# Second parts of weight pieces one tile behind the first, gather rows on VectorE, 17 down products per tile

### What is the reference?

```python
h = _L0_tok_ref(x, L0_tok_weight, L0_tok_proj)
h = h + _L0_attn_ref(_layernorm(h, axis=-1), ...)
h = h + _L0_ffn_ref(_layernorm(h, axis=-1), ...)
# inside _L0_ffn_ref: H = 256, I = 704, E = 8, TOP_K = 2
logits = x @ router_w.T
probs = softmax(logits)
top_w, top_idx = top_k(probs, 2)
g = einsum('th,eih->tei', x, gate_w)
u = einsum('th,eih->tei', x, up_w)
h = silu(g) * u
y = einsum('tei,ehi,te->th', h, down_w, w_te)
```

### What does the change do?

- A weight piece's second part (GpSimd) is made one step after its first part (ScalarE); the pieces are dealt to the steps anew, the next expert's first piece being scaled and rounded one step before its group.
- The row numbers of a gather are copied to their buffer by VectorE and no longer by GpSimd; the first two are copied when the sorting ends.
- The last chunk of the inner dimension holds only 64 new rows, whose weights stand twice, in both halves of the partitions. The second part of those 64 rows of h is now put in the other 64 partitions of the first part, and the chunk's third product is left out: 17 down matmuls per tile and not 18. For this ScalarE rounds the second half in two instructions, VectorE subtracts it in two, and ScalarE copies part of the last weight piece of each expert over its staged values, so that their second part becomes zero.

```diff
 
         def split_in(s):
 
-            return (0, 1) if s == 0 else (s + 1,) if s < PIECES - 1 else ()
+            return (1, 2) if s == 0 else (s + 2,) if s < PIECES - 2 else ()
 
         def run_tiles(step, eng, experts):
 
...
 
                 wait(eng, xeT_ps, at.i - 1)
                 wait(eng, w_slot, at.i - 1)
-                eng.tensor_copy(tok_idx[:, at.u:at.u + 1], tok_of[:, bass.ds(at.i, 1)]).then_inc(tidx, 1)
                 waits_apart(eng, (tok_sb, 1), (tidx, at.i + 1))
                 eng.indirect_dma_start(
                     out=xe[:, at.u, :], out_offset=None, in_=xs,
...
                 if at is not None and after is not None:
                     fetch(after)
                 if prep is not None:
-                    for n in split_in(s):
+                    for n in split_in(s - 1) if s > 0 else (0,):
                         second_weights(*prep, n)
                 if prev is not None:
                     scatter(prev)
...
                 mm.then_inc(gu_ps, 1)
 
             def narrow(at, e):
+                eng.wait_ge(lo_rows, at.i + 1)
                 eng.wait_ge(lo_sb, 2 * at.i + 2)
                 wait(eng, y_sb, at.i)
                 for half in range(2):
...
                         for v in range(2):
                             eng.lower_ap(parts[c][v])
                     for c in range(3):
-                        for h_part, w_part in ((h_hi, 0), (h_hi, 1), (h_lo, 0)):
+                        both = half == 1 and c == 2
+                        for h_part, w_part in ((h_hi, 0), (h_hi, 1)) if both else ((h_hi, 0), (h_hi, 1), (h_lo, 0)):
                             mm = eng.matmul(bank[6][:, 0:D], h_part[:, half, c * P:(c + 1) * P],
                                             parts[c][w_part],
                                             start=(half == 0 and c == 0 and h_part is h_hi and w_part == 0),
-                                            stop=(half == 1 and c == 2 and h_part is h_lo))
+                                            stop=(both and w_part == 1))
                 mm.then_inc(y_ps, 1)
 
             def expert_of(at):
...
             def first_part(r, e, n):
                 waits_apart(eng, (hashed, 5), (scaled_sb, PIECES * r + n + 1))
                 whole, _, hi, _ = weight_piece(e, n)
-                eng.copy(hi, whole).then_inc(w_hi, 1)
+                if n == PIECES - 1:
+                    eng.copy(hi, whole).then_inc(down_hi, 1)
+                    eng.wait_ge(down_hi, r + 1)
+                    eng.copy(whole[0:P - LAST, 2 * D:], hi[0:P - LAST, 2 * D:]).then_inc(w_hi, 1)
+                else:
+                    eng.copy(hi, whole).then_inc(w_hi, 1)
 
             early_expert = []
 
...
                 wait(eng, gu_ps, 2 * at.i - 2)
                 eng.copy(xe_t[:, at.u, :], turned_x[:, 0:2 * KC * P]).then_inc(xeT_sb, 1)
 
+            second_expert = expert_at(eng, 1)
+            scale_piece(1, second_expert, 0)
+            first_part(1, second_expert, 0)
             turned(tile_at(0))
 
-            def experts(r, measured):
-                return (r, expert_at(eng, r)) if r is not None else None
+            def experts(r, following):
+                return r, expert_at(eng, r), following
 
             def step(prev, at, nxt, after, prep, s):
                 if at is None:
                     return
+                pieces = [(prep[0], prep[1], n) for n in split_in(s)] if prep is not None else []
+                if prep is not None and prep[2] is not None and s == PIECES - 1:
+                    pieces = [(prep[2], expert_at(eng, prep[2]), 0)]
                 for half in range(2):
                     n = 2 * at.i + half
                     waits_apart(eng, (gain_sb, 1), (gains_sb, at.i + 1), (gu_ps, n + 1), (hid2_sb, n - 1))
...
                         act = eng.activation(silu[P - LAST:P, 1, 2 * P:3 * P], bank[3][0:LAST, 2 * P:3 * P], ACT.Silu,
                                              scale=tile_gain[0:LAST, at.u, 0:1])
                     act.then_inc(silu_sb, 1)
-                    if half == 0 and prep is not None:
-                        for n in split_in(s):
-                            scale_piece(*prep, n)
+                    if half == 0:
+                        for piece in pieces:
+                            scale_piece(*piece)
                 if nxt is not None:
                     turned(nxt)
                 for half in range(2):
                     n = 2 * at.i + half
                     eng.wait_ge(hid2_sb, n + 1)
                     wait(eng, y_ps, at.i)
-                    eng.copy(h_hi[:, half, :], h_s[:, half, :]).then_inc(hi_sb, 1)
-                if prep is not None:
-                    for n in split_in(s):
-                        first_part(*prep, n)
+                    if half == 0:
+                        eng.copy(h_hi[:, 0, :], h_s[:, 0, :]).then_inc(hi_sb, 1)
+                    else:
+                        eng.copy(h_hi[P - LAST:P, 1, 2 * P:3 * P], h_s[P - LAST:P, 1, 2 * P:3 * P])
+                        eng.copy(h_hi[:, 1, 0:2 * P], h_s[:, 1, 0:2 * P]).then_inc(hi_sb, 1)
+                for piece in pieces:
+                    first_part(*piece)
 
             run_tiles(step, eng, experts)
 
...
             done(eng.tensor_scalar(place_f, place, -1.0, 0.0, ALU.add, ALU.max))
             done(eng.scalar_tensor_tensor(out=place_f, in0=half_f, scalar=float(P), in1=place_f, op0=ALU.mult, op1=ALU.add))
             eng.tensor_copy(tok_of[:, :], place_f).then_inc(tok_sb, 1)
+            eng.wait_ge(tok_sb, 1)
+            for u in range(2):
+                eng.tensor_copy(tok_idx[:, u:u + 1], tok_of[:, u:u + 1]).then_inc(tidx, 1)
 
             done(eng.tensor_scalar(empty, place, 0.0, trash_row[:, 0:1], ALU.is_equal, ALU.mult))
             eng.tensor_tensor(row_of[:, :], empty, place_f, ALU.add).then_inc(row_sb, 1)
...
                 n = 2 * at.i + half
                 eng.wait_ge(hi_sb, n + 1)
                 wait(eng, y_ps, at.i)
-                eng.tensor_tensor(h_lo[:, half, :], h_s[:, half, :], h_hi[:, half, :], ALU.subtract).then_inc(lo_sb, 1)
+                if half == 0:
+                    eng.tensor_tensor(h_lo[:, 0, :], h_s[:, 0, :], h_hi[:, 0, :], ALU.subtract).then_inc(lo_sb, 1)
+                else:
+                    eng.tensor_tensor(h_lo[:, 1, 0:2 * P], h_s[:, 1, 0:2 * P], h_hi[:, 1, 0:2 * P], ALU.subtract).then_inc(lo_rows, 1)
+                    eng.tensor_tensor(h_hi[0:LAST, 1, 2 * P:3 * P], h_s[P - LAST:P, 1, 2 * P:3 * P], h_hi[P - LAST:P, 1, 2 * P:3 * P],
+                                      ALU.subtract).then_inc(lo_sb, 1)
 
             def slot_weight(at):
                 eng.wait_ge(xe_in[at.u], 16 * (at.k + 1))
...
                                          scalar=second[:, bass.ds(at.i, 1)], in1=w_part[:, :], op0=ALU.mult,
                                          op1=ALU.add).then_inc(w_slot, 1)
 
+            def rows_of(at):
+
+                eng.tensor_copy(tok_idx[:, at.u:at.u + 1], tok_of[:, bass.ds(at.i, 1)]).then_inc(tidx, 1)
+
             def result(at):
                 eng.wait_ge(y_ps, at.i + 1)
                 wait(eng, y_out, 16 * (at.i - 1))
...
             def step(prev, at, nxt, after, prep, s):
                 if at is not None:
                     slot_weight(at)
+                    if after is not None:
+                        rows_of(after)
                     eng.wait_ge(gains_sb, at.i + 1)
                     product(at, 0)
                 if prep is not None and s < 3:
```

More of the change, by code:

```diff
@@ L328, in build @@
         ordered, order_sb, gain_part, gains_sb = sem("ordered"), sem("order_sb"), sem("gain_part"), sem("gains_sb")
+        down_hi = sem("down_hi")
         scaled_sb, w_hi, w_lo = sem("scaled_sb"), sem("w_hi"), sem("w_lo")
         x_hi, x_lo = sem("x_hi"), sem("x_lo")
-        silu_clear, hi_sb = sem("silu_clear"), sem("hi_sb")
+        silu_clear, hi_sb, lo_rows = sem("silu_clear"), sem("hi_sb"), sem("lo_rows")
         hid_out = [sem("hid_out0"), sem("hid_out1")]
```

### What did one profiled run look like?

One profiled execution on the slowest core, in us unless ns is written; L12 is line 12 of the kernel. 1 busy time (PEld: TensorE's weight loads), 2 busy tenths in 40 slices (PEclk: granted clock), 3 DMA queues, 4 the chain that ended last, 5 costly groups with the idle time before them and its releaser, 6 DMA issues. The chain is left out here.

```text
span 935.4 us, 31931 instructions
## 1 busy us (share of the span) xinstructions
PE 833.9 (89%) x10430; PEld 703.5 (75%) x10431; DVE 644.8 (69%) x1765; ACT 525.6 (56%) x1244; POOL 497.3 (53%) x711
## 2 busy tenths in 40 slices
PE   3899999999999999952489898898999899999995
PEld 1677777777777777631379798798988899999995
DVE  2477777777777788849777687777776455555553
ACT  1466666666666666542176566656666544555442
POOL 3344444444444443236456667666676755555553
PEclk9799999999999999955599999999999999999998
DMA  6328860010001110000002222222222332223222
GB/s 178 89 58 225 221 180 28 28 28 28 28 28 28 28 30 27 24 24 6 18 18 48 36 35 45 34 44 35 45 34 35 47 47 46 45 39 50 45 42 28
DMA packets 48807, 49.19 MB, mean 53 GB/s; under 512 B 14736, under 2 KB 43152, under 8 KB 48752
## 3 DMA queue, kind: packets, MB, share of 16 engines
q0 software_dynamic: 15680, 20.80, 14.3%
q1 hardware_dynamic: 33072, 27.69, 10.2%
HBM read 30.60 MB, written 17.86 MB: 52 GB/s over the span
## 5 line engine op out<-in xcount | busy, mean ns | idle before, releaser
L848 PE MATMUL bank<-region,gu_all 128*128 128x128 f16 x4686 | 280.1, 220 | 3.9 <-DVE region L1405 3.1
L848 PEld LDWEIGHTS bank<-region,gu_all 128*128 x4686 | 273.9, 98 | 6.5 <-issue 4.8
L610 POOL DMA_INDIRECT out_hidden<-region,row_idx x71 | 121.3, 1709 | 74.3 <-DVE region L1426 37.5
L870 PE MATMUL bank<-down_all,region 128*128 x1278 | 153.9, 276 | 3.3 <-DVE region L1413 1.9
L1405 DVE SCALAR_TENSOR_TENSOR region<-bank,tile_gain,region 128x384 f32<-128x384 f32 x142 | 86.3, 615 | 81.7 <-ACT region L1058 50.4
L870 PEld LDWEIGHTS bank<-down_all,region 128*128 128x128 f16 x1278 | 122.6, 99 | 21.8 <-issue 6.3
L1055 ACT ACTIVATE region<-bank,tile_gain 128x384 f32<-128x384 f32 (+1 forms) x142 | 74.9, 527 | 106.6 <-PE bank L848 105.1
L599 POOL DMA_INDIRECT region<-normed_tokens,tok_idx x71 | 75.0, 1056 | 60.1 <-POOL tok_idx L597 53.1
L918 ACT ACTIVATE region<-bank,region 128x128 f32<-128x128 f32 x256 | 73.2, 369 | 58.2 <-DVE region L1130 58.2
L1070 ACT CAST region<-region 128x384 f16<-128x384 f32 x142 | 65.7, 509 | 68.4 <-PE bank L870 62.9
L954 ACT ACTIVATE region<-bank 128x512 f32<-128x512 f32 x128 | 72.4, 597 | 55.1 <-PE bank L678 55.1
(11 more groups left out here) (211 smaller groups left out, 1433.1 us busy)
## 6 DMA issues: line engine op xcount, KB each, us to landing
gu_all<-in_gate_up SPq DMA_DIRECT2D x16, 352.0 KB, 4.1
normed_tokens<-x_row SPq DMA_DIRECT2D x32, 129.0 KB, 2.4
gu_all<-in_gate_up SPq DMA_DIRECT2D x16, 256.0 KB, 4.2
down_all<-in_down SPq DMA_DIRECT2D x8, 512.0 KB, 5.2
out_hidden<-hidden SPq DMA_DIRECT2D x32, 128.0 KB, 1.7
region<-normed_tokens,tok_idx POOLq DMA_INDIRECT x71, 2.9
out_hidden<-region,row_idx POOLq DMA_INDIRECT x71
region<-in_emb,gathered_idx POOLq DMA_INDIRECT x64, 2.8
```

The source lines that it names most:

```text
L610: eng.indirect_dma_start(out=out, out_offset=bass.IndirectOffsetOnAxis(ap=row_idx[:, at.u:at.u + 1], axis=0), in_=y_s[:, at.u, :], in_offs ...
L848: mm = eng.matmul(out, parts[c][w_part], xe_t[:, at.u, (x_part * KC + c) * P:(x_part * KC + c + 1) * P], start=(c == 0 and x_part + w_part ...
L870: mm = eng.matmul(bank[6][:, 0:D], h_part[:, half, c * P:(c + 1) * P], parts[c][w_part], start=(half == 0 and c == 0 and h_part is h_hi an ...
```

### How fast was the old version?

| | before |
|---|---|
| time, median of 3 | 939.91 us (939.04 to 940.53) |
| the profiled execution: its time, its span | 937.21 us, 935.4 us |
| TensorE matmul busy | 833.9 us (89%) |
| VectorE busy | 644.8 us (69%) |
| ScalarE busy | 525.6 us (56%) |
| GpSimd busy | 497.3 us (53%) |
| TensorE before the transposes of a tile, from 460 us on: idle, ended by the gather | 27.5 us |

### What was predicted before the run?

GpSimd's full cycle was taken to bound prepared tiles by making the gather late. 40 tiles x 0.7 = 28 us plus 29 x 0.12 = 3.5 us, together 31 us off 939.9, gave 909 us, 8 times in 10 between 899 and 924.

### Faster or slower?

New time over old: 0.9633, so faster.

| | before | after |
|---|---|---|
| time, median | 939.66 us (939.04 to 940.53, 4 runs) | 905.09 us (902.86 to 907.99, 4 runs) |
| after over before | | 0.9633, 95% interval 0.9611 to 0.9656 |
| the profiled execution: its time, its span | 937.21 us, 935.4 us | 906.26 us, 904.2 us |
| TensorE matmul busy | 833.9 us (89%) | 822.6 us (91%) |
| VectorE busy | 644.8 us (69%) | 653.5 us (72%) |

A forecast was written before the change was run, and what follows sets the result against it.

The forecast's parts named there:

- GpSimd is full in a prepared tile, and that is why the gather is late: Tiles with weight preparation: GpSimd's serial work and waits take some 7.0 us, all of a tile's time, so TensorE waits.
- Both changes to GpSimd count: GpSimd in prepared tiles: moving the row copy takes off 0.78 us, the vanished wait for ScalarE's first part 0.48.
- GpSimd's cycle falls from some 7.0 us to between 5.0 and 5.8 us, below TensorE's: Prepared tiles: GpSimd's cycle falls to 5.8 us, or 5.0 without the wait behind the copy, below TensorE's 5.9.
- The wait ahead of the gather: GpSimd's wait of 0.73 us a tile behind its row copy; the forecast allowed that it might go too.
- The clock stays at its upper level: Stage of tiles: with the gather in time the clock should stay up; before, 0.97 with preparation, 1.00 without.
- One product fewer takes 0.12 us off all 71 tiles: TensorE's own tile falls by one down product, 0.12 us; the 29 tiles without preparation give 3.5 us.
- A prepared tile takes 6.05 us: A tile with weight preparation was put at 6.05 us, not 6.75; 40 tiles x 0.7 = 28 us.
- half a microsecond twice in 6 tiles: ScalarE in prepared tiles: steps with two pieces may make it late by half a microsecond twice in a group.
- The added instructions: One more short instruction a tile on ScalarE and on VectorE each, estimated at 0.3 us.
- ScalarE stops for GpSimd's second parts and makes it slower: ScalarE stops before the second silu, holding TensorE 0.2 us more in 42 tiles: 948 us; slower had chance 0.04.

### Why was the prediction right in time and wrong about the product?

- *GpSimd is full in a prepared tile, and that is why the gather is late.* This held, and it is the main cause of the 34.6 us: with the row copy on VectorE and the second parts one tile behind the first, and 18 products as before, the kernel took 907.54 us, 31.3 us less than the kernel before beside it, and TensorE's wait for the gather from 500 to 700 us fell from 14.6 to 0.3 us. Over the whole stage of tiles this wait fell from 27.5 to 6.1 us, which is 21.4 of the 33.4 us by which the stage of the profiled execution became shorter. The other 12 us are not idle time by that wait and were not taken apart; the granted clock, 0.97 in two of four stretches of 60 us before and 1.00 in all four after, can have at most 2 x 60 x 0.03 = 3.6 us of them, an estimate.
- *Both changes to GpSimd count.* They do: the kernel before with the row copy moved alone took 921.28 us (17.6 off), with the second parts set back by a tile alone 923.45 us (15.4 off). Together they gave 31.3 us, about the sum of the two. Each alone leaves another wait. With the copy alone GpSimd stands 26.9 us for ScalarE's first part between 500 and 700 us (15.2 before); with the distance alone TensorE waits for VectorE. There VectorE's 24-column product, which makes the tile's gains, lasts 1189 ns on the mean and not 177, as it ends with GpSimd's second part, and ScalarE's silu waits 19.3 us for the gains.
- *GpSimd's cycle falls from some 7.0 us to between 5.0 and 5.8 us, below TensorE's.* GpSimd is no longer the bound: after the change the gather waits 14.9 us (500 to 720 us) for VectorE's row copy and the transposes 0.7 us for the gather. The wait ahead of the gather, which the prediction left open, did shrink: with the copy moved alone it was 0.31 us ahead of most gathers, 0.80 behind GpSimd's own copy before. But the 7.0 us were more than the 6.80 us that a tile took: the record of the copy starts before that of the scatter ahead of it ends (641.69 and 642.26 us in one tile), so that the two cannot simply be added. From scatter to gather, moving the copy saved 0.95 us in the two tiles compared.
- *The clock stays at its upper level.* It did in the prepared stretches: granted 1.00, the upper level, from 500 to 740 us, where two of the four 60 us stretches before had 0.97. TensorE was busy there for 58.45 to 59.30 of 60 us after the change and for 53.60 to 56.23 before.
- *One product fewer takes 0.12 us off all 71 tiles.* This step failed for the prepared ones. It holds in the last tiles, 5.92 to 5.77 us, about 29 x 0.15 = 4 us. A prepared tile takes 6.05 us with 17 products and 6.01 us with 18, and 17 products alone made the kernel before slower, 946.88 us; GpSimd's wait for ScalarE before a second part grew there from 15.2 to 23.1 us between 500 and 700 us, and ScalarE's added work stands ahead of what it waits for. By the medians the whole kernel gains 2.5 us from the product, 907.54 to 905.09, the intervals of their ratios overlap, and the stage of the profiled executions gains nothing (441.0 and 441.2 us). The instructions that were added for it are the likely cause: with the second half of h rounded and subtracted in one instruction each, which leaves out a small part of the result, the kernel took 900.57 us.
- *A prepared tile takes 6.05 us.* It measured 6.05, but that is luck, the sum of two errors: the product was worth nothing there, and what row copy and distance give is larger than was reckoned, 6.80 to 6.01 us without the product's help. The terms that were named, 5.9 less 0.12 and half a microsecond twice in 6 tiles, give 5.95; the last 0.10 has no row behind it. The added instructions had been put at 0.3 us each; rounding the half in two took ScalarE 0.70 us and not 0.51, subtracting it in two took VectorE 0.71 and not 0.55. So the sum, 31 us forecast and 34.6 measured, came out near.
- *ScalarE stops for GpSimd's second parts and makes it slower.* This did not happen: from 500 to 720 us all that ScalarE's scaling is seen to wait for is 3.8 us for VectorE's weight scale, and GpSimd is early.

The prepared tiles gain 42 x 0.75 = 31.5 us and the last ones 29 x 0.15 = 4.4 us, 35.9 together, where the stage of the profiled executions became 33.2 us shorter (474.4 to 441.2). About 2.3 us of the rest stand at its ends, at a lower clock. The first 66 matmuls of gate and up took 5.40 us and then 6.37 us (granted 0.70 and 0.59 there, between the two levels), and the last down products 2.13 us and then 3.49 us (granted 1.00 and 0.57). The last down products before and after:

```profile
925.20 2.13 PE L870 MATMUL bank<-down_all,region 128*128 x18 [1.93 <-DVE region L1413]
...
893.47 3.49 PE L872 MATMUL bank<-down_all,region 128*128 x17 [2.47 <-DVE region L1436]
```

TensorE had stood 2.47 us before the later ones; in the kernel before with 17 products alone it stood as long and took 2.02 us, at a granted 1.00. The first 66 took between 5.40 and 6.49 us in the eight kernels that were run. So these 2.3 us are not put down to the change.

### What carries over to other kernels?

When an engine off the busiest path has a serial cycle that fills the step (here GpSimd: gather, second part, scatter), count its waits for others as part of the cycle. Taking an instruction off it gave 17.6 us here, less than hoped, as part of the time went into a longer wait for what another engine makes; making that a step earlier gave 15.4 us by itself, and both together 31.3 us. An instruction that is saved on the busiest engine is worth its time only in the stretches where that engine is the bound; what it costs on the engines that feed it has to be set against it stretch by stretch: the 0.15 us of a down product were there in the last tiles and gone in the prepared ones. Compare stages and tiles, not only totals, when the part ahead of the change moves by some microseconds from run to run.

### What was not expected of the hardware?

A small VectorE product with both inputs in SBUF (24 columns, 0.18 us alone) lasted to the end of the GpSimd subtraction that had started before it: in the kernel with only the second parts set back by a tile, GpSimd's started at 604.60 us and VectorE's at 604.77, which then took 1.54 us. The Trainium skill's page "SBUF — State Buffer", section "Who interferes with whom", states that a VectorE instruction with two SBUF inputs contends with a GpSimd instruction that reads SBUF, and that the shared port pair is an exclusive lock. The trace agrees: the two ends lie 0.05 us apart, at 606.26 and 606.31 us. VectorE's reduction of the same 24 columns, with one input, was 178 ns on the mean there as elsewhere.

So moving a GpSimd instruction by a microsecond changes which VectorE instruction it holds. Before, it was mostly the slot weight, another small VectorE instruction, at 573 ns on the mean from 500 to 700 us; with the row copy moved alone it is at 905 ns. With the second parts set back by a tile alone the slot weight is at 219 ns and the product of 24 columns at 1189.
